# Down products of a mixture of experts, with the weights instead of the tokens as the stationary operand

## What was changed

The down product swaps its operands: the down weights (128 hidden units x 128 columns of D) are stationary and h with all 512 tokens moves. A chunk is then six matmuls of 512 columns: three for each half of D. y gathers in the same two banks with D on the partitions, bank `dh` holding half `dh` of D for all tokens. The split of the last two chunks goes. Behind the last chunk VectorE copies the first bank to SBUF, ScalarE the second in two pieces, TensorE turns the eight 128 x 128 blocks back into two other banks, and the adds read those.

```diff
-            plan += ([("down", c, range(SLOTS))] if c < CHUNKS - 2 else [] if c == CHUNKS - 2
-                     else [("down", c - early, pair) for pair in ((0, 1), (2, 3)) for early in (1, 0)])
+            plan.append(("down", c))
...
-        y_ps, cwb = [ring[n // 2][:, (n % 2) * D:(n % 2 + 1) * D] for n in range(SLOTS)], [pv, misc]
+        yT_ps, cwb = [ring[dh] for dh in range(KC)], [pv, misc]
+        yT, turned_y = [bb[10 + dh] for dh in range(KC)], scored[0:2]
...
                     col = (q % D_RING) * PIECE + jj * D
-                    for n in slots:
-                        last = passes(y_ps[n], lambda a, c: hr[k % NH][a][:, slot(n)], lambda b, c: wd[b][:, col:col + D], range(1),
-                                      first=(k == 0 and n % 2 == 0), stop=(k == CHUNKS - 1 and n % 2 == 1))
-                    if slots[-1] == SLOTS - 1:
-                        last.then_inc(d_done, 1)
-                    elif k == CHUNKS - 1:
-                        last.then_inc(y_done, 1)
+                    for dh in range(KC):
+                        for i, (a, b) in enumerate(((0, 0), (1, 0), (0, 1))):
+                            last = nc.tensor.matmul(yT_ps[dh][:], wd[a][:, col + dh * P:col + (dh + 1) * P], hr[k % NH][b][:],
+                                                    start=(k == 0 and i == 0), stop=(k == CHUNKS - 1 and i == PARTS - 1))
+                        if dh == KC - 1:
+                            last.then_inc(d_done, 1)
+                        elif k == CHUNKS - 1:
+                            last.then_inc(y_done, 1)
+
+                def turn_y():
+                    pe.wait_ge(bb_done, len(JOBS))
+                    pe.wait_ge(yT_high, 1)
+                    for n in range(SLOTS):
+                        nc.tensor.transpose(turned_y[n // 2][:, (n % 2) * D:(n % 2) * D + P], yT[0][:, slot(n)], ident[:])
+                    for n in range(SLOTS):
+                        if n == 0:
+                            pe.wait_ge(yT_early, 1)
+                        if n == 2:
+                            pe.wait_ge(yT_late, 1)
+                        last = nc.tensor.transpose(turned_y[n // 2][:, (n % 2) * D + P:(n % 2 + 1) * D], yT[1][:, slot(n)], ident[:])
+                        if n % 2:
+                            last.then_inc(y_turned, 1)
...
+                turn_y()
...
+                act.wait_ge(d_done, CHUNKS)
+                nc.scalar.copy(yT[1][:, 0:2 * P], yT_ps[1][:, 0:2 * P]).then_inc(yT_early, 1)
+                nc.scalar.copy(yT[1][:, 2 * P:], yT_ps[1][:, 2 * P:]).then_inc(yT_late, 1)
...
+                dve.wait_ge(y_done, 1)
+                nc.vector.tensor_copy(yT[0][:], yT_ps[0][:]).then_inc(yT_high, 1)
                 for half in range(2):
                     pair = slice(2 * half, 2 * half + 2)
-                    dve.wait_ge(*((d_done, CHUNKS) if half else (y_done, 1)))
-                    nc.vector.tensor_tensor(r2[:, pair].rearrange("p n d -> p (n d)"), ring[half][:],
+                    dve.wait_ge(y_turned, half + 1)
+                    nc.vector.tensor_tensor(r2[:, pair].rearrange("p n d -> p (n d)"), turned_y[half][:],
                                             x1[:, pair].rearrange("p n d -> p (n d)"), ALU.add).then_inc(r2_ready, 1)
```

More of the change, by code:

```diff
@@ L396, in block_program @@
         r2_ready, stats2_ready, mv2_ready, veps2_ready, rstd2_ready, ob_ready, out_stored = sem("r2_ready"), sem("stats2_ready"), sem("mv2_ready"), sem("veps2_ready"), sem("rstd2_ready"), sem("ob_ready"), sem("out_stored")
+        yT_high, yT_early, yT_late, y_turned = sem("yT_high"), sem("yT_early"), sem("yT_late"), sem("y_turned")
         chain = sem("chain")
@@ L692, in weigh, with down @@
                     nc.tensor.matmul(cwb[k % 2][:], sel[:, k * P:(k + 1) * P], cwT[:], start=True, stop=True).then_inc(cwb_done, 1)
-                def down(k, slots):
+                def down(k):
                     q, jj = divmod(k, QJ)
```

## The computation

```python
def expert_step(y, params):
    wgu, wd, cw = params
    g, u = jnp.split(x @ wgu.T, 2, axis=-1)
    h = jax.nn.silu(g) * u
    return y + h @ wd.T * cw[:, None], None
...
x = _layernorm(x + attn(x))
x = _layernorm(x + ffn(x))      # ffn: expert_step summed over the 32 experts
```

## Where the time went without the edit

| what | value |
|---|---|
| time, median of 3 runs | 233.88 us (233.69 to 234.19) |
| the profiled execution's time | 232.46 us |
| its span in the trace, slowest core | 230.8 us (cores 228.1 to 230.8) |
| TensorE (PE) busy | 210.6 us, 91% |
| its weight loads (PEld) busy | 157.2 us, 68% |
| VectorE (DVE) busy | 153.9 us, 67% |
| ScalarE (ACT) busy | 103.0 us, 45% |
| GpSimd (POOL) busy | 84.8 us, 37% |
| PE's share of the chain that ended last | 74% |
| 288 down matmuls, 128 x 256 | 39.6 us |
| their 288 weight loads | 37.3 us |

### Profiler output for the unedited kernel

The page is one execution under the profiler, slowest core; times in us unless marked ns, Lnnn a source line. Parts: engine busy times, 40 slices in busy tenths (PEclk is TensorE's granted clock), DMA queues, the critical chain, the costliest instruction groups (busy, mean ns, idle before and its releaser), DMA issues.

```text
span 230.8 us, 5866 instructions; the slowest of 8 cores (228.1 to 230.8 us)
## 1 busy us (share of the span) xinstructions
PE 210.6 (91%) x1728; PEld 157.2 (68%) x1728; DVE 153.9 (67%) x310; ACT 103.0 (45%) x199; POOL 84.8 (37%) x106
## 2 busy tenths in 40 slices
PE   6998899699978999999999979799999999999980
PEld 4765454465553535768989967578778788999970
DVE  0068989568889696221556981998756456988855
ACT  2163055737855847776224435233332324555310
POOL 0375235426747571000000636928033422335202
PEclk9999999889999999999999999999999999999995
DMA  5399034722314205320000162042200002110002
GB/s 141 107 156 180 12 90 146 197 68 71 87 54 138 72 4 105 98 110 3 3 3 0 22 185 68 1 139 67 71 0 3 3 0 70 20 50 3 0 3 92
DMA packets 8550, 15.26 MB, mean 66 GB/s; under 512 B 2253, under 2 KB 5453, under 8 KB 8520
## 3 DMA queue, kind: packets, MB, share of 16 engines
q1 hardware_dynamic: 6376, 8.44, 13.8%
q0 software_dynamic: 2000, 6.05, 11.3%
q10 hardware_dynamic: 144, 0.38, 0.6%
HBM read 13.53 MB, written 0.52 MB: 61 GB/s over the span
## 4 chain that ended last, share of the span: by engine, by line
PE 74%; DVE 8%; issue 8%; DMA 3%; POOL 2%; ACT 1%; SPq 1%; DVEq 0%; POOLq 0%; ACTq 0%
PE ring L661 21%; PE scored L661 17%; PE ring L542 8%; PE pv L591 6%; PE scored L567 5%; PE misc L517 4%; DMA rankw<-in_rankw 2%; POOL prod L1168 2%; PE misc L630 2%; PE ring L546 1%; PE misc L692 1%; DVE x L922 1%; PE pv L692 1%; DVE mx L886 1%; DMA qs<-mrow 1%
## 5 line engine op out<-in xcount | busy, mean ns | idle before, releaser
L661 PE MATMUL scored<-xr,wg 128*128 128x512 f32 (+1 forms) x264 | 52.9, 349 | 3.5 <-DVE ga L1030 3.5
L886 DVE TENSOR_REDUCE mx<-ring 128x1 f32<-128x512 f32 (+1 forms) x80 | 50.7, 680 | 3.0 <-PE ring L542 1.6
L767 ACT ACTIVATE pr<-scored 128x512 f32<-128x512 f32 x72 | 39.1, 606 | 26.2 <-PE scored L569 11.0
L661 PEld LDWEIGHTS scored<-xr,wg 128*128 128x128 f32 x264 | 41.1, 188 | 11.0 <-issue 5.5
L661 PE MATMUL ring<-wd,hr 128*128 128x256 f32 x288 | 39.6, 295 | 0.0
L661 PEld LDWEIGHTS ring<-wd,hr 128*128 128x128 f32 x288 | 37.3, 190 | 0.8 <-issue 0.2
L1153 POOL TENSOR_TENSOR wg<-stage,wg 128x768 fp32r<-128x768 f32 x16 | 29.1, 1829 | 21.0 <-ACT wg L821 20.9
L542 PE MATMUL ring<-ks,qs 104*128 104x512 bf16 (+1 forms) x96 | 30.8, 351 | 3.7 <-issue 1.5
L813 ACT CAST hr<-hf 128x512 fp32r<-128x512 f32 x24 | 14.8, 620 | 30.8 <-DVE hf L1044 23.5
L807 ACT ACTIVATE th<-scored 128x512 f32<-128x512 f32 (+1 forms) x29 | 14.6, 503 | 29.5 <-PE scored L661 24.1
L1030 DVE SCALAR_TENSOR_TENSOR ga<-th,scored 128x512 f32<-128x512 f32 (+1 forms) x29 | 16.3, 562 | 13.5 <-ACT th L807 13.3
(11 more groups left out here) (168 smaller groups left out, 247.5 us busy)
## 6 DMA issues: line engine op xcount, KB each, us to landing
stage<-in_guT POOLq DMA_DIRECT2D x8, 384.0 KB, 4.0
stage<-in_guT SPq DMA_DIRECT2D x8, 384.0 KB, 4.0
stage<-in_dT SPq DMA_DIRECT2D x5, 384.0 KB, 3.4
stage<-in_dT POOLq DMA_DIRECT2D x3, 384.0 KB, 3.5
xt<-in_xT SPq DMA_DIRECT2D x2, 512.0 KB, 8.1
qs<-qp SPq DMA_DIRECT2D x12, 64.0 KB, 4.8
qs<-qp POOLq DMA_DIRECT2D x12, 64.0 KB, 4.5
sel<-in_sel POOLq DMA_DIRECT2D x1, 576.0 KB, 5.7
```

The source lines that it names most:

```text
L661: last = nc.tensor.matmul(dst, lhs(a, c), rhs(b, c), start=(first and i == 0), stop=(stop and i == len(pairs) - 1))
L767: nc.scalar.activation(pr[x % NPR][:], scored[x % RB][:], ACT.Exp, scale=SCALE).then_inc(exp_done, 1)
L886: nc.vector.tensor_reduce(dst, bank[:, 0:len(unit) * keys].rearrange("p (n k) -> p n k", k=keys), AX.X, ALU.max).then_inc(ring_free, 1)
```

## On the chip

The edit cost 0.9% of the run time.

The changed kernel takes 235.32 us (median, 234.72 to 236.72) against 233.56 us for the kernel before in the same runs: ratio 1.009, 95% interval 1.0062 to 1.0118, so about 2.1 us slower. The profiled execution took 235.15 us; its cores span 229.9 to 233.6 us (228.1 to 230.8 before).

What follows compares the result with a forecast made beforehand. The prediction took TensorE to set the pace through the down chunks, then a serial VectorE tail. Products -0.6 us and first add +2.5 us gave +1.9 us: 235.8 us, range 234.8 to 236.8.

Steps and rivals of the forecast that it cites:

- the products gain 0.02 to 0.03 us a chunk: Down products: six matmuls of 512 columns replace twelve of 256, 0.02 to 0.03 us less per chunk, 24 chunks, 0.6 us.
- the weight loads being hidden: Down products: weight loads already run behind the products, so halving them saves only 0.02 to 0.03 us a chunk.
- the first add comes 1.2 us behind the last product: Start of the tail: copies, transposes and hand-overs put the first add at +1.2 us, moved by 2.5 us.
- its pieces: Before the first add: VectorE copy 0.69 us, four transposes 0.44 to 0.62, ScalarE's first copy 0.37, two hand-overs of 0.1.
- TensorE's granted clock: End of the products: the clock stays at full rate to 225 us, so the transposes should run at it.
- The second half's copy and turns hide under the first half's statistics: Tail: copying and turning the second D half runs beside VectorE's first-half statistics; no term in the sum.
- The rest of the tail keeps its length: Tail after the first add: length unchanged at 8.2 us.
- The way to a faster kernel: Down products: fewer loads and instructions save 0.11 us more per chunk, about 233.2 us; chance of over 0.2% faster 0.06.

## Looking back

### Why the prediction was right on the whole, and which step missed

The forecast was 235.8 us, slower by 1.9 us. Measured were 235.32 us against 233.56, by the ratio (1.009, 1.0062 to 1.0118) 2.1 us slower. The main cause is the one forecast: y lies with D on the partitions when the last product ends, and copies out of PSUM, transposes and hand-overs stand in a row where the first add used to run beside the last products. The first add moved from 1.31 us ahead of the end of the products to 1.19 us behind it, +2.50 us in the mean of the eight cores, while the swapped products gave back 0.66 us. With the copies and the turn put behind the old products, and nothing else changed, the kernel took 236.74 us (ratio 1.0145, 1.0063 to 1.0228) and its tail was 2.78 us longer; with the products swapped and the turn left out it was level with the kernel before (ratio 1.0012, 0.9971 to 1.0052; +0.05 us by the trace).

Point by point:

- That the products gain 0.02 to 0.03 us a chunk, 0.6 us in all, held: 0.66 us over 24 chunks. It rested on the weight loads being hidden, and they were: six loads less per chunk, of 0.19 us each, shortened a late chunk only from 1.43 to 1.39 us, and in 18 us of down products the loads' busy time fell from 17.21 to 12.76 us while the matmuls filled 18.00 us both times. The Trainium skill, "TensorE: Matmul & The Clock Gate", section "The mechanism", says in one place that a weight load overlaps matmuls in flight only where it goes to another row group, and in another that it is also pulled ahead of them where it goes to the background weight buffer. This trace disagrees with the first: these loads use all 128 rows, as the matmuls do, and were busy 17.21 of 18 us beside matmuls that filled all 18.00. It does not show which buffer a load goes to.
- That the first add comes 1.2 us behind the last product held, at 1.19, and so did its pieces: VectorE's copy 0.69 us, done 0.1 us behind the last product; four transposes 0.63; the last two 0.23; ScalarE's first copy 0.37, done at +0.46 and hidden. TensorE's granted clock stayed at 1.00 up to 227 us.
- "The second half's copy and turns hide under the first half's statistics" held: the second add started 2.05 us behind the first, as before.
- "The rest of the tail keeps its length" is the step that failed; the sum had no term for it. From the first add to the last normalized row it took 6.25 us instead of 5.90, on all eight cores. It is a stop of VectorE at a fixed place of its instruction stream and not a cost of the turn: a wait that is already met and a one-column copy, put into the kernel before, in idle time and with neither swap nor turn, bring the same 0.35 us; put into the changed kernel they move the stop two instructions sooner; a wait and twenty copies take it out of the tail, back to 5.90 us. The change puts a wait and a copy ahead of the tail, and so shifts the stop to where nothing hides it. In the kernel before, the same place of the stream, the 699th record, lies right behind the second add's statistics, and no idle time shows there.
- By the trace the terms add up to -0.66 + 2.50 + 0.35 = +2.19 us, less 0.14 us between the last row and the end of the span, which varies from core to core (2.2 to 2.8 us) with the same work. The near hit of the time itself, 1.8 us by the medians, is thus no proof that every term was right: the stop's 0.35 us lies within the scatter of the times.
- The way to a faster kernel, 0.11 us more off each chunk from fewer loads and instructions, did not come: a late chunk took 1.39 us, as the gate and up products of the same shape did before.

What VectorE does in the stop is not recorded, but the traces show what goes with it. Count everything that they record of VectorE, its waits included. The stop in the tail stands between the 699th and the 700th record in the changed kernel, in the old and in the changed kernel with two instructions more, and in the old products with the turn, on all eight cores. On every core of all eight kernels that were run, VectorE also takes 0.42 us from the 187th to the 188th record, where the same pair of steps takes 0.07 us in its three other places. 512 records lie between the two places. And a packet of 8,192 bytes goes with the stop in the tail, on a DMA queue that the page calls "instruction":

```profile
q14 instruction: 13, 0.11, 0.1%
```

In the changed kernel the last such packet starts 1.04 to 1.06 us after VectorE's stop in the tail began, 1.79 to 1.81 us behind the start of the second add. With two instructions more it follows the stop to its new place (0.64 to 0.77 us behind that start), and with twenty-one more it comes 3.34 to 3.37 us ahead of the first add, and no stop is in sight. In the kernel before it comes 1.85 to 2.06 us behind the start of the second add, with no stop in sight. All this would fit an engine that stands while it moves on to a new block of instructions. No run took the fetch away, so that it is the cause stays an inference.

The Trainium skill, "Runtime: NRT & Kernel Launch", section "Instruction fetch mechanics", says that an engine's instructions are fetched in blocks of 256 and that crossing from one to the next is mostly hidden. The 512 records between the two places would be two such blocks. Hidden the stop was in the kernel before, but in the changed one 0.35 us of it stood in plain sight.

### What to carry to other kernels

Price a swap of operands in two places: in the steady stretch by what the same columns cost in the other shape, and at the end by what becomes serial when the result lies the wrong way round. Where weight loads are hidden, fewer of them gain next to nothing (0.66 us over 24 chunks here), and that can't pay for 2.5 us of copying and turning. An early signal is worth only what its reader can start on: the first bank 0.71 us sooner gave 0.71 us to an add that reads it, and 0.07 us once ScalarE's copy of the other bank stood between.

### What the runs showed that was not expected

- VectorE stopped for about 0.35 us at one fixed place of its instruction stream (0.40 us of "issue" in the chain of waits where 0.04 is usual), 512 records behind another such place, and two instructions that cost nothing by themselves moved it into or within the serial tail. A difference of 0.15% between two kernels can come from how many instructions stand ahead of such a tail.
- Two 128 x 128 fp32 transposes cost 0.23 us right behind four others, and 0.42 us when TensorE had stood 0.17 us before them.
